# The adjacency loads of a graph-attention kernel, asked for on two DMA queues in place of one

**Profiler page.** How to read it: one execution, slowest core, us unless ns; L and a number is a source line. 1 busy time by engine, 2 the same in 40 slices (tenths; PEclk the granted TensorE clock), 3 DMA queues, 4 the chain that set the end, 5 groups by cost and what they waited for, 6 DMA issues and landing times.

```text
span 757.1 us, 12731 instructions
## 1 busy us (share of the span) xinstructions
PE 557.3 (74%) x2722; PEld 367.7 (49%) x2757; DVE 679.1 (90%) x2804; ACT 546.7 (72%) x663; POOL 471.3 (62%) x397
## 2 busy tenths in 40 slices
PE   2886668777787777787787778777877677678766
PEld 1752246544455455454454444554454444345445
DVE  8957789989999999899889889999999989998995
ACT  2857857777777787778777777777768777776720
POOL 3003767776777787657666666666656765765573
PEclk9996788878888888878878888878879989987887
DMA  8999999999999999999999999999999999999931
GB/s 325 427 424 424 413 381 411 411 412 414 415 414 416 413 415 413 413 415 415 416 415 415 416 414 415 414 416 417 414 413 419 412 415 414 416 415 414 412 118 30
DMA packets 53318, 299.12 MB, mean 395 GB/s; under 512 B 11072, under 2 KB 12736, under 8 KB 20531
## 3 DMA queue, kind: packets, MB, share of 16 engines
q1 hardware_dynamic: 41010, 281.36, 90.5%
q0 software_dynamic: 12288, 17.55, 6.6%
HBM read 298.78 MB, written 8.52 MB: 406 GB/s over the span
## 4 chain that ended last, share of the span: by engine, by line
DMA 55%; DVE 15%; PE 9%; issue 7%; POOL 7%; ACT 6%; POOLq 1%; SPq 0%; ACTq 0%; DVEq 0%
DMA adj_ring<-in_adj_dram 49%; POOL near_all L540 6%; DMA near_all<-table,edge_index 6%; ACT edge L586 5%; PE words L1401 4%; DVE found L835 2%; DVE edge L793 2%; DVE stats L751 2%; PE summed L1443 1%; DVE work L782 1%; DVE codes_left L850 1%; PE words L1363 1%; DVE found L854 1%; DVE codes L840 1%; ACT edge L592 1%
## 5 line engine op out<-in xcount | busy, mean ns | idle before, releaser
L540 POOL DMA_INDIRECT near_all<-table,index x320 | 397.1, 1241 | 253.7 <-issue 226.1
L1401 PE MATMUL words<-edge,eye_bits 128*128 128x512 bf16 x990 | 269.5, 411 | 7.3 <-issue 4.6
L586 ACT ACTIVATE edge<-adj_ring 128x2048 bf16<-128x2048 f32 x124 | 236.3, 1906 | 32.1 <-DMA adj_ring<-in_adj_dram 27.2
L592 ACT ACTIVATE edge<-edge 128x2048 bf16<-128x2048 bf16 x124 | 236.8, 1910 | 3.9
L793 DVE TENSOR_SCALAR edge<-adj_ring 128x2048 bf16<-128x2048 f32 x132 | 164.1, 1245 | 25.0 <-DMA adj_ring<-in_adj_dram 23.6
L1401 PEld LDWEIGHTS words<-edge,eye_bits 128*128 128x128 bf16 x1024 | 102.6, 114 | 139.4 <-issue 50.2
L1424 PE MATMUL small<-child_more,work 128*128 128x44 f32 x128 | 29.4, 322 | 149.5 <-DVE work L926 149.5
L1443 PE MATMUL summed<-work,eye 128*128 128x128 f32 x640 | 123.5, 364 | 1.0 <-DVE work L1000 1.0
L1443 PEld LDWEIGHTS summed<-work,eye 128*128 128x128 f32 x640 | 114.5, 271 | 1.2 <-DVE work L1000 1.2
L1424 PEld LDWEIGHTS small<-child_more,work 128*128 128x128 f32 x128 | 22.9, 225 | 154.3 <-DVE child_more L920 154.1
L835 DVE MAX8 found<-words 128x8 int32<-128x256 f32 x256 | 91.0, 418 | 6.1 <-PE words L1401 4.7
(11 more groups left out here) (104 smaller groups left out, 772.7 us busy)
## 6 DMA issues: line engine op xcount, KB each, us to landing
adj_ring<-in_adj_dram SPq DMA_DIRECT2D x256, 1024.0 KB, 17.6
near_all<-table,index POOLq DMA_INDIRECT x320
table<-near_all SPq DMA_DIRECT2D x4, 1056.0 KB, 11.6
x_all<-in_x_dram SPq DMA_DIRECT2D x4, 1024.0 KB, 10.2
out_dram<-x_all SPq DMA_DIRECT2D x3, 1024.0 KB, 17.1
near_all<-table,edge_index POOLq DMA_INDIRECT x64, 5.5
out_dram<-x_all SPq DMA_DIRECT2D x1, 512.0 KB, 23.8
out_dram<-x_all SPq DMA_DIRECT2D x1, 256.0 KB, 2.1
```

The source lines that it names most:

```text
L540: pool.indirect_dma_start(near[k][:, s, :], None, table, bass.IndirectOffsetOnAxis(ap=index[k][:, s:s + 1].bitcast(U32), axis=0), bounds_c ...
L586: nc.scalar.activation(edge[b][:, q * CHUNK:(q + 1) * CHUNK], adj_ring[:, b * CHUNKS + q, :], ACT.Sign) \
L592: nc.scalar.activation(edge[b][:, q * CHUNK:(q + 1) * CHUNK], edge[b][:, q * CHUNK:(q + 1) * CHUNK], ACT.Relu).then_inc(edges_by_scalar, 1)
L1401: done = nc.tensor.matmul(words[b][:, h * BANK:(h + 1) * BANK], eye_bits[:, c, :], edge[b][:, at:at + BANK], start=False, stop=(c == BITS ...
```

**Timings so far.**

- time before, median of 3: 758.12 us (757.09 to 759.02)
- time of the profiled execution: 758.95 us
- its span: 757.1 us
- VectorE busy: 679.1 us, 90%
- TensorE matmul, weight load: 557.3 us, 367.7 us
- ScalarE busy: 546.7 us, 72%
- GpSimd busy: 471.3 us, 62%
- bytes moved by DMA: 299.12 MB, mean 395 GB/s
- hardware queue, its share of 16 engines' span: 281.36 MB, 90.5%
- software queue (the gathers): 17.55 MB, 6.6%

**Task.**

```
h   = relu(layernorm(x))
wh  = (h @ weight).reshape(n, H, F)
e   = leaky_relu(a_src . wh[parent] + a_dst . wh[child], 0.2)
att = softmax(where(adj > 0, e, NEG_BIG), axis=1)
out = x + einsum('njh,jhf->nhf', att, wh)
```

**Patch.** ScalarE asks on its own queue for chunks 0 and 2, two tiles ahead, right behind the relu of the chunk whose slot is used again. SyncE asks for chunks 1 and 3 alone from tile 4 on; the loads of tiles 0 to 3 stay with SyncE. ScalarE's loop now counts turns of eight tiles, as the address needs.

```diff
             for a in range(4, TURN):
-                load_tile(0, a)
+                load_tile(0, a, VECTOR_CHUNKS)
             with sp.Fori(1, BITS) as turn:
                 for a in range(TURN):
-                    load_tile(turn, a)
+                    load_tile(turn, a, VECTOR_CHUNKS)
...
-            def step(i, r):
+            def load_ahead(turn, a, q):
+                later, a = divmod(a + 2, TURN)
+                s = a % 2 * CHUNKS + q
+                act.dma_start(adj_ring[:, s:s + 1, :], adj_rows[:, one(turn + later), a, q * CHUNK:(q + 1) * CHUNK]) \
+                    .then_inc(adj_landed[s], 16)
+
+            def step(i, r, turn, g):
                 now, nk, n = at(i, r)
+                loads_ahead = not isinstance(now, int) or 2 <= now < TILES - 2
...
                     if converting:
                         take_sign(now, nk % 2, 2 * n + nk // 2, q)
                         keep_positive(now, nk % 2, q)
+                        if loads_ahead:
+                            load_ahead(turn, g * LISTS + r, q)
...
-            every_step(act, step)
+            def steps(turn, halves):
+                for g in halves:
+                    for r in range(LISTS):
+                        step(2 * turn + g, r, turn, g)
+
+            steps(0, range(2))
+            with act.Fori(1, BITS - 1) as turn:
+                steps(turn, range(2))
+            steps(BITS - 1, range(2))
```

**Predicted.** The prediction took the steady part to be bound by DMA. To 758 us it added 8 us, a quarter of up to 30 us lost to later edge gathers, with no change from the adjacency stream: 766 us, range 752 to 790 us.

**Effect.** The edit hardly moved the run time (+0.22%).

| | before | after |
|---|---|---|
| median of 20 runs | 758.25 us (756.75 to 759.69) | 759.66 us (757.48 to 762.48) |
| ratio, 95% interval | | 1.0022, 1.0013 to 1.0031 |
| profiled execution, its span | 758.95 us, 757.1 us | 760.75 us, 758.8 us |

The change costs 0.2%: 1.4 us between the medians, 1.7 us by the ratio. Busy times hardly move: VectorE 678.5 us, ScalarE 542.1 us. The DMA queues of the page after the change (packets, MB, share of 16 engines): a second hardware queue has 40% of the engines' time.

A forecast was written before the change was run, and what follows sets the result against it.

The forecast's parts named there:

- The direction: Whole kernel: slower, at 766 us, with chances of 0.51 for slower, 0.32 for within 0.3% and 0.17 for faster.
- The steady part is bound by DMA, and no bytes are removed: Between 400 and 600 us: DMA share 1.02 at 415 GB/s is the bound, and the change removes no bytes.
- ScalarE asks one relu, 1.9 us, later: ScalarE's loads: asked for one relu (1.9 us) later, a tenth of the queue's depth, which costs nothing.
- So the adjacency stream alone gives no change: Adjacency loads: freeing SyncE from waiting in order buys nothing, as loads are asked for some 20 us before landing.
- A second deep queue makes the edge gather up to 2.8 us longer: Edge gather amid the stream: if engines take turns between queues, a second deep queue costs it up to 2.8 us more.
- Up to 0.5 us per tile is lost, and a quarter of it counts: 8 us: VectorE's wait for the edge gather: up to 0.5 us per tile or 30 us in all, a quarter counted, some 8 us.
- A wait there drains the queues and so shortens the gathers again: VectorE's wait for the edge gather: it drains the queues and shortens later gathers, so only a quarter of the loss counts.
- The other side, 754 us: Faster case, chance 0.17: queues interleave without harming gathers, chunks arrive in parallel, both engines' chunk waits shrink by a few us.

**Why the prediction was right on the direction and wrong on the size.**

**The main cause.** The kernel is bound by its load stream, and the chunks (1 MB of `adj` each, four a tile) that the change leaves on SyncE's queue, which VectorE waits for, become complete 2.3 us later than before (mean of tiles 41 to 61; ScalarE's 1.0 us later), so VectorE begins its last chunk 2.1 us later; this is the traced execution, 1.8 us longer than that of before. The rate is not the cause: from 200 us on both kernels move 415 GB/s. Two things make these chunks late. One is the ramp, before 200 us, where the second queue delays what all gathers wait for and 1.2 MB are not moved: with the second queue for tiles 4 and 5 alone the kernel took 0.12% more (0.03 to 0.21), for tiles 4 to 23 alone 0.15% more (0.04 to 0.26), and with one queue and only the gathers begun late (74.7 in place of 67.1 us) 0.36% more. The other is the order of landing afterwards: with the second queue only from tile 24 on the kernel took 0.28% more, and with it given up again at tile 40 nothing (0.9997).

**The direction.** It came out right by luck. The loss was forecast by way of the edge gather in the steady part, and came by way of the loads, which the prediction had put at no change.

**The steady part is bound by DMA, and no bytes are removed.** Right: 415 GB/s with one queue or two. The Trainium skill, page "DMA: Bandwidth & Descriptors", section "Issuing engines are not separate DMA queues", says that DMAs from different engines run on the same 16 DMA engines and interleave, so that issuing from several saves only issue time. The equal rates agree.

**ScalarE asks one relu, 1.9 us, later.** Wrong in its size, and it bears on nothing here: the load goes out 0.13 us after the relu has begun.

**"So the adjacency stream alone gives no change."** This step failed. It looked at the depth of the queue and not at its order. On one queue chunks land in the order in which they are needed, 2.8 us apart. A new queue starts empty and is served beside one that is full, so its loads overtake. That happened twice.
- At 58.8 us ScalarE's first loads shared the engines with SyncE's queue, in which tile 3, the last store of the table that the gathers read and its last row, the mean row (asked for by 52.9 us), were still in line. Every gather waits for those stores: the first began at 72.1 us in place of 67.1 us. ScalarE's loads of tiles 4 and 5 alone cost 0.12% (0.03 to 0.21); with them back on SyncE's queue and both queues from tile 6 on the first gather began at 67.6 us and 0.09% were left (0.00 to 0.18).
- Later the queues stay out of step. Loads asked for between 560 and 700 us land after 17.6 us on ScalarE's queue and 19.5 us on SyncE's; a chunk that is early only sits in its slot while the other is waited for. With two queues from tile 24 on the gap is 15.8 to 19.2 us and the loss 0.28%, at nearly equal bytes by 700 us: SyncE's chunks land 2.9 us later than with one queue, ScalarE's 1.1 us earlier. With the second queue given up again at tile 40 both are back within 0.1 us. In the changed kernel they are 2.3 and 1.0 us late. By the medians the second queue for tiles 4 and 5 alone costs 0.12%, and from tile 6 on 0.09%, of 0.22% together; but the intervals are as wide as these numbers, so how the loss divides between ramp and order stays open.

The Trainium skill, page "DMA: Bandwidth & Descriptors", section "Queues, rings and completion order", says that each DMA engine goes round-robin between the queues that have work, a packet at a time. By that rule a short new queue gets as large a share as a long old one; the 9.8 us on the new queue beside 24.4 us on the old one, for loads asked for in the 12 us behind the switch at tile 24, agree.

**A second deep queue makes the edge gather up to 2.8 us longer.** The mechanism is real, the term was mis-sized: 0.6 us in the steady part, 5.5 to 6.1 us to landing. VectorE's waits for it rose from 4.8 to 21.2 us in the whole kernel.

**Up to 0.5 us per tile is lost, and a quarter of it counts: 8 us.** This step failed too, and it made the 766 us: 8 us were forecast and 1.4 us measured. It charged waits of VectorE against its idle time. What matters is the pace of the tile loop against the pace of the loads. Between 200 and 330 us, where the engines are behind the loads, one use of the edge gather follows the last after (322.2 - 207.8) / 11 = 10.40 us before and (329.7 - 202.4) / 12 = 10.61 us after the change. (Before the change 4.4 us of waits for loads fall into this stretch, so its own pace is, if anything, shorter.) The load-bound pace is (690.8 - 408.8) / 26 = 10.85 us. So some 0.2 of 0.45 us of room per tile are eaten, and by this path the steady part costs nothing; the engines only catch up later. In the changed kernel VectorE waits for no load between 200 and 600 us and for six after that, as the loop has caught up. With both queues from tile 6 on the pace is 10.69 us, with ScalarE's queue for tiles 4 and 5 only 10.39, with late gathers on one queue 10.32: the pace follows the number of queues. That the longer gather is what slows it is likely and not shown: VectorE waited 5.1 us for edge gathers in this stretch, and 1.2 us before the change, but with two queues ScalarE also asks for loads, 0.34 us each, and no run has the one without the other. With both queues from tile 6 on VectorE waited for a single load, 0.5 us, so there the loop hardly caught up, and the slower pace may be part of that kernel's 0.09%.

```profile
L920 DVE SCALAR_TENSOR_TENSOR child_more<-slot_of,edge_record,near_all x12: 252/262/265, 207.8 to 322.2; 128x44 f32<-128x44 f32 x12
...
L920 DVE SCALAR_TENSOR_TENSOR child_more<-slot_of,edge_record,near_all x27: 251/257/310, 408.8 to 690.8; 128x44 f32<-128x44 f32 x27
```

```profile
L937 DVE SCALAR_TENSOR_TENSOR child_more<-slot_of,edge_record,near_all x13: 252/263/328, 202.4 to 329.7; 128x44 f32<-128x44 f32 x13
```

(The first fence is the use of the edge gather in the kernel before, in two stretches, the second in the changed one: count, duration in ns, first and last start.)

**"A wait there drains the queues and so shortens the gathers again."** Not seen in the steady part: the DMA share stays at 1.01 to 1.02.

**The other side, 754 us.** It held that the waits of both engines for chunks would shrink and save a few us. They fell from 50.9 to 4.9 us, but because the engines ran further behind the loads, and no time came of it.

**What to carry to other kernels.**

When one queue is saturated, its order is part of the design: moving some of its loads to a second queue added no bandwidth here, but let them overtake, and what they overtake may be what everything waits for. Judge a load by when its last part lands and by who waits for it, and not by the bytes moved: one kernel here was 0.5 MB short at 700 us and lost nothing, and another was 0.2 MB short and lost 0.28%. Price a longer side path in a load-bound loop against the gap between the loop's own pace and the loads' pace, and look separately at the ramp, where the loop had no such gap to catch up in. A switch of queues in the middle of a full stream costs for as long as the skew stands, here 0.28% to the end and nothing once undone.

**What the runs showed of the hardware.**

A new queue beside one 18.6 us deep landed its first 1 MB loads in 9.8 us, while those asked for on the old queue in the same 12 us took 24.4 us, with the total at 416 GB/s. The sixteen parts of one 1 MB load can land far apart: 11.2 us for chunk 3 of tile 60 before the change (677.2 to 688.4 us). The unequal times of the two queues did not even out by themselves over 40 tiles (15.8 and 19.2 us at the end). A DMA instruction of ScalarE placed behind an activation went out 0.13 us after that activation had begun. The runs of the kernel with two queues spread more widely (757.48 to 762.48 us) than those with one (756.75 to 759.69 us); no run explains this.
